# Attention and a GRU on eight cores: r and z input projections as one 256-column piece, and idle matmuls ahead of attention's scores

## The diff under test

The recurrence: r and z become one share "rz", whose matmuls write 256 columns instead of 128, in 4 pieces instead of 8; a block's pieces stand in every second step (0, 2, 4, 6 for rz, 8, 10, 12, 14 for n); the transpositions of y stand in steps 3, 7, 11 and 15 of a chunk. ACT empties the merged sum with two copies in one step. A wait of DVE for n's projection stands a little later in its step. Attention: the three parts of the split queries have two buffers each, used in turn by groups, with semaphores of their own; and matmuls on an unused operand are added on PE at five places of the first stages.

```diff
-Y_LAG = 4
+Y_AT = [KF * k + KF - 1 for k in range(KF)]
...
 def rz_shares(block):
-    return [("r", block, 0), ("z", block, 0)]
+    return [("rz", block, 0)]
...
+SLOTS = [*range(0, BLOCK // 2, 2), *range(BLOCK // 2, BLOCK, 2)]
 for n in range(1, BLOCKS):
...
-            FILL_AT[BLOCK * (n - 1) + KF * at + f] = (len(SHARES), f)
+            FILL_AT[BLOCK * (n - 1) + SLOTS[KF * at + f]] = (len(SHARES), f)
...
-    q_hi = sb("q_hi", [P, T], BF16)
-    q_mid = sb("q_mid", [P, T], BF16)
-    q_lo = sb("q_lo", [P, T], BF16)
+    q_hi, q_mid, q_lo = ([sb(f"q_{part}_{i}", [P, T], BF16) for i in range(2)] for part in ("hi", "mid", "lo"))
...
-        wait(eng, stacked2, STACKED2 * G.n)
-        wait(eng, stacked1, STACKED1 * G.n)
-        eng.tensor_copy(q_hi[:, :], q_live[:, :]).then_inc(hi_made, 1)
+        hi, mid = q_hi[G.side], q_mid[G.side]
+        wait(eng, stacked2[G.side], STACKED2 * G.turn)
+        wait(eng, stacked1[G.side], STACKED1 * G.turn)
+        eng.tensor_copy(hi[:, :], q_live[:, :]).then_inc(hi_made, 1)
...
+        def keep_busy(count):
+            for _ in range(count):
+                pe.matmul(final[:, :], idle[:, 0:P], idle[:, :], start=True, stop=True)
...
                 pe.matmul(bank[:, :], keys1[G.third][:, h, times(i)], qrys1[G.third][:, h, :],
                           start=True, stop=True).then_inc(peek_done, 1)
+                if G.n == 0:
+                    keep_busy(1)
...
             if i == 0 and h == 0:
+                if G.n == 0:
+                    keep_busy(12)
                 pe.wait_ge(max_in, PLACED * (G.n + 1))
...
                 for early in (projected, projected.shift(1)):
                     project(early)
+                    keep_busy(6)
                     if early.n == 0:
                         pe.wait_ge(const_in, 32)
                     turn_values(early)
+                keep_busy(14)
...
-            if kind == "r":
+            if kind == "rz":
                 wait(act, biased, n)
-                act.activation(gi_rows[:, 0:PAIR], gi_sum[i % 2][:, 0:PAIR], ACT.Copy).then_inc(gi_made, 1)
-            elif kind == "z":
+                act.activation(gi_rows[:, 0:PAIR], gi_sum[i % 2][:, 0:PAIR], ACT.Copy)
                 act.activation(gi_rows[:, PAIR:ROW].rearrange("p (h n) -> p h n", h=PARTS)[:, :, 0:GATE],
-                               gi_sum[i % 2][:, 0:PAIR].rearrange("p (h n) -> p h n", h=PARTS),
+                               gi_sum[i % 2][:, PAIR:2 * PAIR].rearrange("p (h n) -> p h n", h=PARTS),
                                ACT.Copy).then_inc(gi_made, 1)
...
-                    cols = 2 * PAIR * j + (PAIR if kind == "z" else 0)
-                    mm = pe.matmul(gi_sum[i % 2][DK * j:DK * j + DK, 0:PAIR],
+                    cols = 2 * PAIR * j
+                    mm = pe.matmul(gi_sum[i % 2][DK * j:DK * j + DK, 0:2 * PAIR],
                                    xT[:, f, BLOCK * n:BLOCK * n + BLOCK, :].rearrange("p s b -> p (s b)"),
-                                   wih[:, f, cols:cols + PAIR], start=first, stop=last)
+                                   wih[:, f, cols:cols + 2 * PAIR], start=first, stop=last)
...
-            if t > CH and Y_LAG <= t % CH < Y_LAG + KF:
-                turn_y(t // CH - 1, t % CH - Y_LAG)
+            if t > CH and t % CH in Y_AT:
+                turn_y(t // CH - 1, Y_AT.index(t % CH))
```

More of the change, by code:

```diff
@@ L83 @@
         for f in range(KF):
-            FILL_AT[BLOCK * (n - 1) + KF * at + f] = (len(SHARES), f)
+            FILL_AT[BLOCK * (n - 1) + SLOTS[KF * at + f]] = (len(SHARES), f)
         SHARES.append(share)
 EVACUATE_AT = {t + 1: i for t, (i, f) in FILL_AT.items() if f == KF - 1}
-BIAS_AT = {t + 1: SHARES[i][1] for t, i in EVACUATE_AT.items() if SHARES[i][0] == "z"}
+BIAS_AT = {t + 1: SHARES[i][1] for t, i in EVACUATE_AT.items() if SHARES[i][0] == "rz"}
 def shares_until(kind, n):
@@ L107, in __init__ @@
         self.n, self.batch, self.half, self.third = n, n // NG, n % NG, n % 3
+        self.side, self.turn = n % 2, n // 2
     @property
@@ L181, in attention @@
     hi_made, rest_made, mid_made, lo_made = sem("hi_made"), sem("rest_made"), sem("mid_made"), sem("lo_made")
-    stacked1, stacked2 = sem("stacked1"), sem("stacked2")
+    stacked1, stacked2 = ([sem(f"stacked{n}_{i}") for i in range(2)] for n in (1, 2))
     v_turned, v_copied = sem("v_turned"), sem("v_copied")
@@ L210, in split @@
         eng.wait_ge(q_masked, G.n + 1)
-        wait(eng, stacked2, STACKED2 * G.n)
-        wait(eng, stacked1, STACKED1 * G.n)
-        eng.tensor_copy(q_hi[:, :], q_live[:, :]).then_inc(hi_made, 1)
+        hi, mid = q_hi[G.side], q_mid[G.side]
+        wait(eng, stacked2[G.side], STACKED2 * G.turn)
+        wait(eng, stacked1[G.side], STACKED1 * G.turn)
+        eng.tensor_copy(hi[:, :], q_live[:, :]).then_inc(hi_made, 1)
         eng.wait_ge(hi_made, G.n + 1)
-        eng.tensor_tensor(q_live[:, :], q_live[:, :], q_hi[:, :], ALU.subtract).then_inc(rest_made, 1)
+        eng.tensor_tensor(q_live[:, :], q_live[:, :], hi[:, :], ALU.subtract).then_inc(rest_made, 1)
         eng.wait_ge(rest_made, G.n + 1)
-        eng.tensor_copy(q_mid[:, :], q_live[:, :]).then_inc(mid_made, 1)
+        eng.tensor_copy(mid[:, :], q_live[:, :]).then_inc(mid_made, 1)
     @block.sync
@@ L234, in stack @@
             for buffers, quarter in places:
-                sp.dma_start(buffers[G.third][DK * quarter:DK * quarter + DK, :, :], part[:, :]).then_inc(done, 16)
+                sp.dma_start(buffers[G.third][DK * quarter:DK * quarter + DK, :, :],
+                             part[G.side][:, :]).then_inc(done[G.side], 16)
         def stack_first(G):
@@ L256, in stack_second @@
                              row[G.batch:G.batch + 1, :].rearrange("o (h t) -> o h t", h=1)
-                             .to_broadcast([1, HG, T])).then_inc(stacked2, 16)
+                             .to_broadcast([1, HG, T])).then_inc(stacked2[G.side], 16)
         def place_max(G):
@@ L309, in _ @@
                 pool.wait_ge(mid_made, projected.n + 1)
-                pool.tensor_tensor(q_lo[:, :], q_live[:, :], q_mid[:, :], ALU.subtract).then_inc(lo_made, 1)
+                side = projected.side
+                if projected.n > 1:
+                    pool.wait_ge(stacked1[side], STACKED1 * projected.turn)
+                    pool.wait_ge(stacked2[side], STACKED2 * projected.turn)
+                pool.tensor_tensor(q_lo[side][:, :], q_live[:, :], q_mid[side][:, :], ALU.subtract).then_inc(lo_made, 1)
             if G.exists:
@@ L466, in peeks @@
             if first == 0 and last > 0:
-                pe.wait_ge(stacked1, STACKED1 * (G.n + 1))
+                pe.wait_ge(stacked1[G.side], STACKED1 * (G.turn + 1))
             for s in range(first, last):
@@ L485, in score_tile @@
             if i == 0 and h == 0:
+                if G.n == 0:
+                    keep_busy(12)
                 pe.wait_ge(max_in, PLACED * (G.n + 1))
-                pe.wait_ge(stacked2, STACKED2 * (G.n + 1))
+                pe.wait_ge(stacked2[G.side], STACKED2 * (G.turn + 1))
             pe.matmul(score[h % 2][:, :], keys2[G.third][0:PASS2, h, times(i)], qrys2[G.third][0:PASS2, h, :],
@@ L545, in _ @@
         pe.wait_ge(idle_set, 1)
-        for _ in range(WARM_UP):
-            pe.matmul(final[:, :], idle[:, 0:P], idle[:, :], start=True, stop=True)
+        keep_busy(WARM_UP)
         pe.wait_ge(wq_in, 16)
@@ L756, in add_bias @@
         def add_bias(n):
-            pool.wait_ge(gi_made, shares_until("z", n))
+            pool.wait_ge(gi_made, shares_until("rz", n))
             if n == 0:
@@ L823, in _ @@
         act.wait_ge(rows_zeroed, 2)
-        for i in range(PARTS):
-            evacuate(i)
+        evacuate(0)
         act.wait_ge(zeroed, 2 * PARTS)
@@ L868, in _ @@
                 evacuate(EVACUATE_AT[t])
-            if t > CH and t % CH == Y_LAG + KF:
+            if t > CH and t % CH == Y_AT[-1] + 2:
                 copy_y(t // CH - 1)
@@ L903, in _ @@
         for t in range(D):
-            if t % CH == 0 and t > 0:
-                dve.wait_ge(gi_made, shares_until("n", t // CH))
             dve.wait_ge(r_done, t + 1)
@@ L910, in _ @@
                 dve.wait_ge(gi_made, RZ_SHARES + PC)
+            elif t % CH == 0:
+                dve.wait_ge(gi_made, shares_until("n", t // CH))
             scan_n(t, 0)
```

## The program it belongs to

```python
def attend(x, mask, Wq, Wo):                 # x (16, 256, 512), mask (16, 512)
    xt = x.transpose(0, 2, 1)                # B, T=512, D=256
    q = (xt @ Wq.T).reshape(B, T, 8, 32).transpose(0, 2, 1, 3)
    scores = 32 ** -0.5 * einsum('bhqd,bhkd->bhqk', q, q)
    logits = (scores * cmask + (1 - cmask) * -1e30) * rmask   # mask over keys, over queries
    ctx = einsum('bhqk,bhkd->bhqd', softmax(logits), q)
    return (merge_heads(ctx) @ Wo.T).transpose(0, 2, 1)

def cell(h, x):                              # h, x (16, 512)
    i_r, i_z, i_n = split(x @ W_ih + b_ih, 3)
    h_r, h_z, h_n = split(h @ W_hh + b_hh, 3)
    r, z = sigmoid(i_r + h_r), sigmoid(i_z + h_z)
    n = tanh(i_n + r * h_n)
    return (1 - z) * n + z * h

x = x + attend(x, mask, Wq, Wo)
x = x + scan(cell, h0=mask, steps=x along its axis of 256)    # all in float32
```

## The kernel as it stood

| What | us |
|---|---|
| time before, median of 3 runs (915.87 to 920.22) | 920.15 |
| profiled execution, its own time | 927.88 |
| its span (slowest core, number 6) | 924.6 |
| spans of the 8 cores | 911.4 to 924.6 |
| PE busy | 878.8 |
| PE weight loads busy | 699.4 |
| DVE busy | 513.3 |
| ACT busy | 445.3 |
| POOL busy | 195.4 |

### Profiler output for the unedited kernel

How to read it: one execution, slowest core, us unless ns; L and a number is a source line. 1 busy time by engine, 2 the same in 40 slices (tenths; PEclk the granted TensorE clock), 3 DMA queues, 4 the chain that set the end, 5 groups by cost and what they waited for, 6 DMA issues and landing times.

```text
span 924.6 us, 59480 instructions; the slowest of 8 cores (911.4 to 924.6 us)
## 1 busy us (share of the span) xinstructions
PE 878.8 (95%) x26591; PEld 699.4 (76%) x26598; DVE 513.3 (56%) x2672; ACT 445.3 (48%) x2439; POOL 195.4 (21%) x612
## 2 busy tenths in 40 slices
PE   6698999999999999999999999999999999999997
PEld 2222378888888888888888888888888888788776
DVE  3658447555555555555555555555555555555554
ACT  1245545455454545455554454454454454444544
POOL 3477721111111121111111111111111211111111
PEclk8799999999999999999999999999998999999999
DMA  7785300000000000000000000000000000000000
GB/s 128 124 189 156 109 11 9 9 5 13 5 13 4 14 5 24 5 13 5 13 4 13 4 5 24 5 13 4 13 4 13 5 25 5 12 5 10 8 5 14
DMA packets 13922, 24.25 MB, mean 26 GB/s; under 512 B 1858, under 2 KB 10722, under 8 KB 13668
## 3 DMA queue, kind: packets, MB, share of 16 engines
q1 hardware_dynamic: 13668, 20.46, 9.8%
HBM read 9.91 MB, written 1.05 MB: 12 GB/s over the span
## 4 chain that ended last, share of the span: by engine, by line
PE 74%; DVE 8%; ACT 3%; issue 1%
PE zn_sums L963 40%; PE r_sums L963 29%; PE gi_sum L938 3%; DVE n_pairs L886 2%; DVE turned L881 2%; ACT z_triples L843 2%; DVE states L900 2%; PE gi_sum L944 1%; ACT h_triples L846 1%; DVE turned_z L888 1%; PE y_turned L956 0%; ACT L827 0%; ACT y_rows L820 0%; DVE y L722 0%; ACT r_sums L811 0%
## 5 line engine op out<-in xcount | busy, mean ns | idle before, releaser
L963 PE MATMUL zn_sums<-whh,states 128*2 128x128 f32 x16384 | 561.8, 277 | 1.0 <-issue 0.3
L963 PEld LDWEIGHTS zn_sums<-whh,states 128*2 128x2 f32 x16384 | 420.8, 86 | 45.2 <-DVE states L900 3.9
L963 PE MATMUL r_sums<-whh,states 128*2 128x128 f32 x8192 | 326.4, 276 | 17.8 <-DVE states L900 15.6
L963 PEld LDWEIGHTS r_sums<-whh,states 128*2 128x2 f32 x8192 | 197.2, 86 | 82.4 <-DVE states L900 70.1
L769 POOL COPY h_triples<-states 128x4 f32<-128x4 f32 x512 | 96.8, 189 | 670.6 <-DVE states L900 670.6
L881 DVE STREAM_TRANSPOSE turned<-r_sums 128x64 f32<-128x64 f32 x256 | 67.9, 265 | 256.3 <-PE r_sums L963 256.3
L838 ACT ACTIVATE turned<-turned 128x4 f32<-128x4 f32 x256 | 40.4, 158 | 283.6 <-DVE turned L881 283.6
L843 ACT ACTIVATE z_triples<-turned_z 128x4 f32<-128x4 f32 x512 | 106.4, 208 | 111.7 <-DVE turned_z L888 111.4
L886 DVE STREAM_TRANSPOSE n_pairs<-zn_sums 128x64 f32<-128x64 f32 x512 | 155.0, 303 | 7.1 <-PE zn_sums L963 3.5
L900 DVE TENSOR_TENSOR_SCAN states<-z_triples,h_triples 128x12 f32<-128x12 f32 x512 | 93.4, 182 | 88.9 <-ACT h_triples L846 62.6
L888 DVE STREAM_TRANSPOSE turned_z<-zn_sums 128x64 f32<-128x64 f32 x512 | 106.1, 207 | 0.0
(11 more groups left out here) (91 smaller groups left out, 420.7 us busy)
## 6 DMA issues: line engine op xcount, KB each, us to landing
wih<-in_wih SPq DMA_DIRECT2D x4, 768.0 KB, 7.2
whh<-in_whh SPq DMA_DIRECT2D x4, 768.0 KB, 8.0
keys<-q_hi SPq DMA_DIRECT2D x12, 128.0 KB, 3.5
qrys<-q_hi SPq DMA_DIRECT2D x12, 128.0 KB, 3.6
even_seeds<-seed_rows SPq DMA_DIRECT2D x16, 96.0 KB
odd_seeds<-seed_rows SPq DMA_DIRECT2D x16, 96.0 KB
x_proj<-in_x SPq DMA_DIRECT2D x4, 256.0 KB, 3.4
keys<-q_mid SPq DMA_DIRECT2D x8, 128.0 KB, 4.3
```

Source lines behind the costliest of these rows:

```text
L963: mm = pe.matmul(bank[DK * j:DK * j + B, 0:PAIR], states[:, t, k // PC, :, k % PC, 2], whh[:, k, j, at:at + PAIR], start=False, stop=(k == ...
```

## A guess before measuring

The prediction took the recurrence, about nine tenths of the span, to be bound at full clock by the chain through `states`. Its terms, 3.6 - 2.5 - 2.5 - 0.5 = -1.9 us, gave 918 us, range 909 to 927.

## Timing with the edit

Faster: a run takes 0.92% less time than it did.

The kernel takes 910.48 us (median of 6 runs, 908.99 the lowest) against 919.15 us before (6 runs): a ratio of 0.9908, with a 95% interval from 0.9886 to 0.993, so about 8.5 us or 0.9% less.

A forecast was written before the change was run, and what follows sets the result against it.

The forecast's parts named there:

- A 256-column piece exposes about 0.06 us in 60 steps, +3.6 us, and the emptied steps give nothing back: Recurrence: long piece needs about 0.44 us issue against a 0.38 us gap; +3.6 us, freed steps 0 at full clock.
- The feared 0.22 us per piece: Recurrence: second 128 columns miss the gap, +13 us; with delayed scores about 930 us; slower by over 0.5%: 0.22.
- y's transpositions behind an empty step save 12 x 0.21 = 2.5 us: Recurrence: transposition steps, 3.21 us behind a piece, fit the gap behind an empty step's end; -2.5 us.
- At full clock an ordinary step lasts 3.0 us and is bound by the chain through the states: Recurrence, nine tenths of the span: TensorE waits for DVE before next r products even with a piece; steps 3.00 us.
- The time moves by the sum of the terms of one core: Whole kernel: 3.6 - 2.5 - 2.5 - 0.5 = -1.9 us, so about 918 us.
- Attention: -2.5 us from a warm TensorE, -0.5 from the second buffers: Attention: added matmuls hold the clock up for first group's exps, -2.5 us; splitting queries by parity removes waits, -0.5.

The follow-up runs named there:

- the padded kernel: Kernel after plus eight tiny matmuls of zeros ending each of 135 steps without piece or transposition; mean span 916.4 us, one execution at full clocks 923.59 us.

## Review

### Why the prediction was right about the median step and missed the larger part of the gain

The prediction was 918 us, with a change of less than 0.5% as the likeliest outcome; it came out at 910.5, faster by 0.9%. Its range of 909 to 927 held it, near the lower end, and its likeliest outcome was wrong.

- *A 256-column piece exposes about 0.06 us in 60 steps, +3.6 us, and the emptied steps give nothing back.* Right for the median step: 3.053 us with a long piece, 3.00 for every other kind, so +3.2 us. The feared 0.22 us per piece did not come.
- *y's transpositions behind an empty step save 12 x 0.21 = 2.5 us.* Right: the step went from 3.21 to 3.00 us.
- *At full clock an ordinary step lasts 3.0 us and is bound by the chain through the states.* This is the step that failed. It holds for the median step, not for the sum. TensorE also stood still for 0.15 to 0.6 us at a time while it waited for nothing that the profile names: 3.3 us per core before, 0.8 after. Of the time of the steps above 3.00 us each, what is neither long pieces nor transpositions fell from 7.9 - 2.5 = 5.4 us to 4.5 - 3.2 = 1.3, so by about 4 us per core. Most of that is in the steps with a gap and the ones right behind, which a late step delays as well: 4.2 us before, 0.8 after. The prediction took its step time from undisturbed steps and had no term for the gaps.
- *The time moves by the sum of the terms of one core.* It is the slowest core's. That stood 5.7 us above the mean before and 2.5 after: 3.2 us more that no row of one core shows. The gaps fall on the cores unevenly (0.4 to 4.8 us before, 0 to 1.5 after), and they mark the slowest core: in five of the six profiled executions of the experiments it is the one with the most gap time (with attention's part alone, for instance, 7.0 us on the core of 915.5 us and 1.7 on one of 906.9).
- *Attention: -2.5 us from a warm TensorE, -0.5 from the second buffers.* The sum is near in the trace (the recurrence's first piece starts 1.7 us earlier, in the mean of the cores), the split is wrong, and the -0.5 came from no row. With the added matmuls alone the mean span stayed at 913.0 us against 912.3 before: the earlier queries waited 2.17 instead of 0.70 us for the DMAs that still read the single buffer. With both the gain arrives: attention's whole part alone took 3.3 us off the mean span. Whether the second buffers alone would give it was not tried.

The main cause of the measured gain, and of what the sum lacked, is that TensorE asks for fewer instructions per microsecond (65.9 in the recurrence against 66.9 on undisturbed cores before) and so stands still less often where one block of 256 instructions ends and the next begins: about 4 of the 5.9 us between the two traces. The gaps stand, 843 of 844 in eight executions, at one place of every 256 of TensorE's instructions. The test that brings them back adds to the kernel after 16 instructions in each of 135 empty steps, which cost no step time by themselves (3.00 us, with 0.16 us of waiting left): the gaps went from 0.8 to 9.7 us per core and the mean span from 905.9 to 916.4 us, past the kernel before (912.3 in the same series). The opposite case agrees: short pieces for r and z again, spread with every fourth step empty, bring the gaps back to 3.9 us and are 2.3 us slower on the mean than the kernel after, though they save the 3.2 us of the long pieces. Merging r and z halves the instructions of those projections for the same columns, though only 1.7% of all that TensorE runs. Putting the pieces in every second step adds little: with them in a row the kernel took 911.4 us and the gaps were 2.3 us per core.

That the next block arrives late in a gap follows from the place of the gaps and from the packets of the instruction queue behind them, one for each block; the trace does not show when a block can be used, and no run changed that queue itself. The Trainium skill, "Runtime: NRT & Kernel Launch", section "Instruction fetch mechanics", has instructions fetched in 16 KiB blocks of 256. The trace agrees: 208 packets with 3.41 MB before, 16.4 KB each, and gaps at one place of every 256 instructions. The section calls the cost of crossing a block's end "mostly hidden". Here 89 of 1589 crossings of the recurrence cost over 0.15 us before, 24 of 1573 after and 252 of 1614 in the padded kernel: mostly hidden, and the rest is the largest term that the sum lacked.

For the undisturbed die of before against the cores after, the traces account for the 5.9 us between them: the recurrence's second step starts 2.5 us earlier, which is attention's part and the first step's, the transpositions save 2.5, the long pieces cost 3.2, and what is left of the steps, mostly gaps, gives 4.0. Over all executions the means are 7.4 us apart, from two series of runs; the 1.5 us more are open. The low granted clock of die 1 in the one profiled execution of before is not the cause: later executions of before without it, all clocks above 0.98, were as slow, at 917.8 to 925.1 us.

### What to carry to other kernels

Where TensorE issues many short matmuls with little slack, count its instructions per microsecond, add up the idle time of its weight loads with the releaser "issue", and look whether these gaps stand a constant number of instructions apart (here 256); fewer, wider matmuls can pay even where they lengthen the step that holds them. With many cores and the slowest one as the metric, a rare stall counts more than its mean: compare the spread of the cores before and after. And work that only comes earlier gains nothing while a single buffer is still being read: take away both waits.

### What the runs showed of the hardware

- TensorE can stand still for 0.15 to 0.6 us at the end of a block of 256 instructions, and mostly does so more often the more of them it runs per us (the recurrence in one profiled execution of each kernel; one execution's sum is rough):

| recurrence | matmuls and weight loads per us | gaps per core | us per core |
|---|---|---|---|
| long pieces, in every second step (after) | 65.9 | 3 | 0.8 |
| long pieces, in a row | 65.8 | 7 | 2.3 |
| short pieces, in a row (before; rate of die 0) | 66.9 | 11 | 3.3 |
| short pieces, spread | 67.0 | 14 | 3.9 |
| long pieces, padded | 67.7 | 32 | 9.7 |

  A step holds 192 matmuls and weight loads, with a piece 208, which is 69 per us in a step of 3.00 us. Pieces in a row put eight or twelve such steps behind each other, which fits the second line; the rates are means and do not show a threshold.
- A transposition with 128 weight columns starts after a gap of 0.20 us behind an input piece (before) and of 0.22 us behind the products for z and n (after); both of these write strips of 32 partitions.
- In one execution of before, granted clock was 0.81 for stretches on cores 6 and 7 together, a third as long on 4 and 5, and never on die 0; here 10 us of core 6:

```profile
598.00:608.00 10.00, 10.00 (x316) 8.79 (x312) 5.28 (x30) 4.43 (x29) 2.07 (x7) 0.81 0.10 22
```

  That is between the two levels of 1.2 and 2.4 GHz (granted clock 0.5 and 1.00). Steps with a piece took 3.41 us there instead of 3.00.
